# First attention layer of a fused four-layer kernel: row stacks for all sixteen heads, first scores three heads ahead, maxima in the rows one head sooner

### What is the reference?

```python
x = x + _L0_attn_ref(_layernorm(x, axis=-1), wq, wk, wv, wo)

def _L0_attn_ref(x, wq, wk, wv, wo):          # 16 heads, head width 8
    q = einsum('bsd,de->bse', x, wq) -> heads
    k = einsum('bsd,de->bse', x, wk) -> heads
    v = einsum('bsd,de->bse', x, wv) -> heads
    q, k = _rope(q), _rope(k)
    scores = q @ k.T / sqrt(8), causal mask
    o = softmax(scores) @ v
    return einsum('bsd,de->bse', o, wo)
```

### What does the change do?

The stacks hold all sixteen heads (four groups), each group with its own semaphore, so that a group of a batch waits only for the same group of the batch before. The maxima buffer goes from two heads to four. First scores run three heads ahead. The maxima of head n+1, not n, are turned and copied into the rows during head n's step. The second half of the stacks is cleared (and the rows of ones beyond the first group are set) by VectorE after its work on the first batch's q and k, and the reads of group 2 of batch 0 wait for that.

```diff
@@ -1201,11 +1201,11 @@
     PARTS = 3
     ROWS = 32 * PARTS
     BLOCK = PARTS * DH
-    KEEP = 2 * PER
+    KEEP = H
     PSLOTS = 8
     MSLOTS = 4
     assert PSLOTS * sum(unit_width_t(u) for u in range(NU)) == PROBS_COLS
-    SCORES = 2
+    SCORES = 3
     G = H // PER
 
     FIRST = ["tokens", "q", "q swapped", "k", "k swapped", "v"]
@@ -1254,7 +1254,7 @@
         causal_t = sb("causal_t", [P, P], BF16)
 
         v = [sb("v_even", [P, TB, H, 32]), sb("v_odd", [P, TB, H, 32])]
-        neg_max = sb("neg_max", [P, 2, TB])
+        neg_max = sb("neg_max", [P, MSLOTS, TB])
         rest = sb("rest", [P, TB])
         zero = sb("zero", [P, TB])
         max_parts = sb("max_parts", [P, MSLOTS, TB, PARTS], BF16)
@@ -1273,8 +1273,8 @@
                 "setup values_laid filled rotating rot_ready leading left q_parted k_parted rows_written scores_done "
                 "max_ready max_split max_turned max_rows keyed_done probs_ready inv_ready added").split())
         emptied = [sem("emptied_even"), sem("emptied_odd")]
-        stacked = [sem("stacked_even"), sem("stacked_odd")]
-        SETUP, STACKS = 10, 4
+        stacked = [sem(f"stacked_{g}") for g in range(G)]
+        SETUP, STACKS = 13, 4
         SPLIT = 4
         WRITES = PARTS * PARTS + PARTS
         READS = 2 * PARTS
@@ -1302,11 +1302,11 @@
             return head(b, n) < B * H
 
         def read_keys(eng, b, g):
-            at = g % 2 * PER
+            at = g * PER
             for i in range(PARTS):
                 eng.dma_start(k_stack[32 * i:32 * i + BLOCK, at:at + PER, :],
                               k_rows[b % 2, g * PER:(g + 1) * PER, :, :, :].rearrange(
-                                  "n j d s -> (j d) n s")).then_inc(stacked[g % 2], 16)
+                                  "n j d s -> (j d) n s")).then_inc(stacked[g], 16)
 
         with nc.Block() as block:
             @block.sync
@@ -1337,8 +1337,8 @@
                 for b in range(B):
                     half = b % 2
                     if b >= 2:
-                        for parity in range(2):
-                            sp.wait_ge(stacked[parity], (b - 1) * (G // 2) * 16 * READS)
+                        for g in range(G):
+                            sp.wait_ge(stacked[g], (b - 1) * 16 * READS)
                     for j, parted in enumerate((q_parted, k_parted)):
                         for i in range(PARTS - 1):
                             sp.wait_ge(leading, b * 4 + j * 2 + i + 1)
@@ -1347,14 +1347,16 @@
                         write_rows(half, j, PARTS - 1)
                     sp.wait_ge(rows_written, (b + 1) * 16 * WRITES)
                     for g in range(G):
-                        number, at = b * G + g, g % 2 * PER
-                        if number >= 2:
-
-                            sp.wait_ge(keyed_done, (number - 1) * PER * NU)
+                        number, at = b * G + g, g * PER
+                        if b >= 1:
+
+                            sp.wait_ge(keyed_done, (number - G + 1) * PER * NU)
+                        if number == 2:
+                            sp.wait_ge(setup, STACKS + 3)
                         for i in range(PARTS):
                             sp.dma_start(q_stack[32 * i:32 * i + BLOCK, at:at + PER, :],
                                          q_rows[half, g * PER:(g + 1) * PER, i, :, :, :].rearrange(
-                                             "n r d s -> (r d) n s")).then_inc(stacked[g % 2], 16)
+                                             "n r d s -> (r d) n s")).then_inc(stacked[g], 16)
                         if number >= 1:
                             read_keys(sp, b, g)
                     if b == 0:
@@ -1389,6 +1391,11 @@
                         act.wait_ge(left, b * 2 + j + 1)
                     act.activation(parts[:, b % 2, j, i, :], (part if i else rot)[:, j, :],
                                    ACT.Copy).then_inc(leading, 1)
+
+                def copy_maxima(number):
+                    act.wait_ge(max_turned, number + 1)
+                    act.activation(q_stack[ROWS:ROWS + PARTS, number % KEEP, :], psM[ROWS:ROWS + PARTS, :],
+                                   ACT.Copy).then_inc(max_rows, 1)
 
                 def step(b, n):
                     if b >= 1 and n == 1:
@@ -1404,9 +1411,8 @@
                             copy_values(b + 1)
                     if n in (7, 10, 13):
                         copy_sums(b, (7, 10, 13).index(n))
-                    act.wait_ge(max_turned, head(b, n) + 1)
-                    act.activation(q_stack[ROWS:ROWS + PARTS, n % KEEP, :], psM[ROWS:ROWS + PARTS, :],
-                                   ACT.Copy).then_inc(max_rows, 1)
+                    if exists(b, n + 1):
+                        copy_maxima(head(b, n + 1))
                     if n % PER == 0 and head(b, n) >= PSLOTS:
 
                         g = head(b, n) // PER - PSLOTS // PER
@@ -1425,6 +1431,7 @@
                 read_keys(act, 0, 0)
                 act.wait_ge(values_laid, 3)
                 copy_values(0)
+                copy_maxima(0)
                 for b in range(B):
                     for n in range(H):
                         step(b, n)
@@ -1437,7 +1444,7 @@
                     m = head(b, n) * NU + u
                     if u == 0 and n % PER == 0:
                         number = head(b, n) // PER
-                        pe.wait_ge(stacked[number % 2], (number // 2 + 1) * 16 * READS)
+                        pe.wait_ge(stacked[number % G], (number // G + 1) * 16 * READS)
                     if m >= 2:
 
                         pe.wait_ge(max_ready, m - 1)
@@ -1529,9 +1536,11 @@
                     for u in range(NU):
                         scores(0, n, u)
                 pe.wait_ge(values_laid, 3)
+                turn_maxima(0, 0)
                 for b in range(B):
                     for n in range(H):
-                        turn_maxima(b, n)
+                        if exists(b, n + 1):
+                            turn_maxima(*divmod(head(b, n + 1), H))
                         ahead = exists(b, n + SCORES)
                         if ahead:
                             scores(b, n + SCORES, 0)
@@ -1566,9 +1575,9 @@
 
                         pool.wait_ge(max_turned, head(b, n) - MSLOTS + 1)
                     parts_of = max_parts[:, n % MSLOTS, :, :]
-                    c(pool.tensor_tensor(parts_of[:, :, 0], neg_max[:, n % 2, :], zero[:, :], ALU.add))
+                    c(pool.tensor_tensor(parts_of[:, :, 0], neg_max[:, n % MSLOTS, :], zero[:, :], ALU.add))
                     c.wait()
-                    c(pool.tensor_tensor(rest[:, :], neg_max[:, n % 2, :], parts_of[:, :, 0], ALU.subtract))
+                    c(pool.tensor_tensor(rest[:, :], neg_max[:, n % MSLOTS, :], parts_of[:, :, 0], ALU.subtract))
                     c.wait()
                     c(pool.tensor_tensor(parts_of[:, :, 1], rest[:, :], zero[:, :], ALU.add))
                     c.wait()
@@ -1615,11 +1624,11 @@
 
                 def maxima(b, n, u):
                     m = head(b, n) * NU + u
-                    if u == 0 and head(b, n) >= 2:
-                        dve.wait_ge(max_split, (head(b, n) - 1) * SPLIT)
+                    if u == 0 and head(b, n) >= MSLOTS:
+                        dve.wait_ge(max_split, (head(b, n) - MSLOTS + 1) * SPLIT)
                     dve.wait_ge(scores_done, m + 1)
                     for i, at in UNITS[u]:
-                        last = dve.tensor_reduce(neg_max[:, n % 2, i:i + 1], psA[:, m % 2, at:at + (i + 1) * P],
+                        last = dve.tensor_reduce(neg_max[:, n % MSLOTS, i:i + 1], psA[:, m % 2, at:at + (i + 1) * P],
                                                  AX, ALU.max, negate=True)
                     last.then_inc(max_ready, 1)
 
@@ -1652,11 +1661,11 @@
 
                 c = Chain(dve, setup)
                 c(dve.memset(zero[:, :], 0.0))
-                c(dve.memset(q_stack[:, :, :], 0.0))
-                c(dve.memset(k_stack[0:ROWS, :, :], 0.0))
+                c(dve.memset(q_stack[:, 0:2 * PER, :], 0.0))
+                c(dve.memset(k_stack[0:ROWS, 0:2 * PER, :], 0.0))
                 dve.wait_ge(core.first_x_loaded, 16)
                 ln.vector(dve, 0, tokens(0), normal)
-                c(dve.memset(k_stack[ROWS:P, :, :], 1.0))
+                c(dve.memset(k_stack[ROWS:P, 0:PER, :], 1.0))
                 assert c.n == STACKS
                 core.wait_weights(dve, "L0a_first")
                 for j, kind in enumerate("qk"):
@@ -1666,6 +1675,9 @@
                     for i in range(2):
                         leave(0, j, i)
                 core.wait_weights(dve, "L0a")
+                c(dve.memset(q_stack[:, 2 * PER:KEEP, :], 0.0))
+                c(dve.memset(k_stack[0:ROWS, 2 * PER:KEEP, :], 0.0))
+                c(dve.memset(k_stack[ROWS:P, PER:KEEP, :], 1.0))
                 c(dve.tensor_copy(causal_t[:, :], w["causal_t"]))
                 dve.wait_ge(core.masks_loaded, 16)
```

### What did one profiled run look like?

One profiled execution on the slowest core, in us unless ns is written; L12 is line 12 of the kernel. 1 busy time (PEld: TensorE's weight loads), 2 busy tenths in 40 slices (PEclk: granted clock), 3 DMA queues, 4 the chain that ended last, 5 costly groups with the idle time before them and its releaser, 6 DMA issues. The chain is left out here.

```text
span 1783.4 us, 29575 instructions
## 1 busy us (share of the span) xinstructions
PE 1418.9 (80%) x10353; PEld 995.6 (56%) x10353; DVE 1033.3 (58%) x3024; ACT 810.2 (45%) x1783; POOL 367.9 (21%) x554
## 2 busy tenths in 40 slices
PE   3868896898899888978999999987964437955397
PEld 1445553465666566656667666756961216833287
DVE  5646653788776677533555555653226964446543
ACT  1646663566656565525655655544641113311111
POOL 1212221543232324110000000042053410011130
PEclk7989997899999999989999999998996658965599
DMA  4322212000000000013000000023653000020110
GB/s 134 130 80 76 76 41 83 22 22 22 22 22 21 2 23 22 2 42 122 1 1 1 1 1 1 1 72 108 172 147 150 0 1 0 1 71 9 34 30 25
DMA packets 59854, 79.94 MB, mean 45 GB/s; under 512 B 8084, under 2 KB 48702, under 8 KB 57790
## 3 DMA queue, kind: packets, MB, share of 16 engines
q1 hardware_dynamic: 56570, 71.98, 13.7%
q0 software_dynamic: 2816, 5.77, 1.1%
q10 hardware_dynamic: 324, 0.30, 0.1%
HBM read 53.53 MB, written 17.04 MB: 40 GB/s over the span
## 5 line engine op out<-in xcount | busy, mean ns | idle before, releaser
L1622 DVE TENSOR_REDUCE L0a_neg_max<-L0a_psA 128x1 f32<-128x512 f32 (+3 forms) x256 | 109.2, 485 | 77.7 <-PE L0a_psA L1448 73.5
L1416 ACT ACTIVATE arena<-L0a_psB 128x512 f32<-128x512 f32 (+1 forms) x192 | 90.7, 524 | 61.4 <-PE L0a_psB L1473 61.2
L2476 PE MATMUL L0f_psR<-arena,L0f_hT 128*128 128x512 f32 x192 | 104.4, 646 | 13.8 <-ACT L0f_hT L2350 11.1
L2290 POOL TENSOR_TENSOR L0f_qk<-L0f_qk,L0f_part 128x512 f32<-128x512 f32 x64 | 81.0, 1266 | 148.8 <-DVE L0f_part L2558 148.8
L1832 ACT ACTIVATE L1a_probs<-L1a_psS,L1a_neg_max 128x512 f32<-128x512 f32 (+3 forms) x128 | 67.2, 528 | 70.8 <-DVE L1a_neg_max L2061 70.8
L1445 PE MATMUL L0a_psA<-L0a_k_stack,L0a_q_stack 96*128 96x512 bf16 (+3 forms) x256 | 68.5, 319 | 35.8 <-DMA L0a_k_stack<-L0a_k_rows 25.7
L2547 DVE TENSOR_REDUCE L0f_norms<-L0f_squares 128x8 f32<-128x512 f32 x64 | 43.7, 683 | 73.8 <-ACT L0f_squares L2355 73.7
L1927 PE MATMUL L1a_psS<-L1a_xT,L1a_proj 128*128 128x512 f32 (+3 forms) x256 | 85.0, 454 | 0.0
L1469 PE MATMUL L0a_psB<-L0a_q_stack,L0a_k_stack 99*128 99x512 bf16 (+3 forms) x256 | 66.3, 311 | 18.0 <-ACT L0a_q_stack L1408 18.0
L2297 POOL TENSOR_TENSOR L0f_qk<-L0f_qk,L0f_inv_norm 128x512 f32<-128x512 f32 x64 | 65.3, 1042 | 69.6 <-DVE L0f_inv_norm L2580 69.6
L1817 ACT ACTIVATE L1a_proj<-L1a_psJ 128x512 f32<-128x512 f32 x128 | 77.1, 602 | 3.4 <-PE L1a_psJ L1900 2.1
(11 more groups left out here) (540 smaller groups left out, 3731.9 us busy)
## 6 DMA issues: line engine op xcount, KB each, us to landing
arena<-in_L1f_up SPq DMA_DIRECT2D x46, 258.0 KB, 2.5
arena<-in_L3f_gate_up SPq DMA_DIRECT2D x4, 1536.0 KB, 12.3
L0a_q_rows<-L0a_parts SPq DMA_DIRECT2D x36, 128.0 KB, 2.4
L0a_q_stack<-L0a_q_rows SPq DMA_DIRECT2D x48, 96.0 KB
L0a_k_stack<-L0a_k_rows SPq DMA_DIRECT2D x45, 96.0 KB
L0f_v_over<-L0f_v SPq DMA_DIRECT2D x8, 520.0 KB, 5.7
L0f_v_over<-L0f_v SPq DMA_DIRECT2D x8, 390.0 KB, 3.8
arena<-in_L1a_qkv SPq DMA_DIRECT2D x1, 3072.0 KB, 10.4
```

Source lines behind the costliest of these rows:

```text
L1416: act.activation(probs[:, n % PSLOTS, unit_at[u]:unit_at[u] + unit_width_t(u)], psB[:, u, 0:unit_width_t(u)], ACT.Exp).then_inc(probs_read ...
L1622: last = dve.tensor_reduce(neg_max[:, n % 2, i:i + 1], psA[:, m % 2, at:at + (i + 1) * P], AX, ALU.max, negate=True)
L2290: pool.tensor_tensor(at, at, part[:, n % 2, :], ALU.add).then_inc(added_swapped, 1)
L2476: last = pe.matmul(ps, hT[:, t * P:(t + 1) * P], w["wqkv"][:, l, "qkv".index(kind), :], start=True, stop=True)
```

### How long did it take before?

| | before |
|---|---|
| median of 3 runs | 1787.26 us (1782.83 to 1789.83) |
| the profiled execution | 1785.2 us, span 1783.4 us |
| TensorE matmul busy | 1418.9 us (80%) |
| VectorE busy | 1033.3 us (58%) |
| ScalarE busy | 810.2 us (45%) |
| GpSimd busy | 367.9 us (21%) |
| mean granted TensorE clock | 0.89 |

### What was expected?

The prediction took TensorE to set the pace in the first layer, up to about 290 us; 10.4 + 3.5 + 9 = 23 us off 1787.3 gave 1764 us, range 1754 to 1775.

### Did it help?

Run time went down by 0.64%.

| | before | after |
|---|---|---|
| median | 1787.26 us | 1773.5 us (1770.72 to 1779.21, 5 runs) |
| the profiled execution | 1785.2 us, span 1783.4 us | 1770.72 us, span 1768.9 us |
| last matmuls of the first layer start at | 291.66 us | 276.17 us |
| mean granted TensorE clock | 0.89 | 0.89 |

The ratio of the times is 0.9936, with a 95% interval of 0.9914 to 0.9957: faster by 0.64%, that is 11 us (8 to 15). The medians lie 13.8 us apart, the two profiled spans 14.5 us. Inside the trace the first layer alone ends 15.5 us sooner. The forecast was 23 us.

A forecast was written before the change was run, and what follows sets the result against it.

The forecast's parts named there:

- the seam: First layer, batch 0 to batch 1: TensorE's 10.4 us wait for rows from DRAM goes, plus 3.5 us from the clock.
- the lead: First layer, keyed scores: one head of lead removes 18.0 us of maxima waits, VectorE's 8.3 us wait grows; 9 us net.
- TensorE would not fall to 1.2 GHz: Behind the stall between batches TensorE ran at granted clock 0.50; without the gap, an estimated further 3.5 us gained.
- the need for sixteen heads of rows: With room for all sixteen heads, stack reads and weight loads go out before 55 us, removing the 10.4 us stall.
- the ring and the weight loads: Sync queue: batch 1's row writes issue only at 88.66 us, behind weight loads and stack reads held by the two-group ring.
- The rival: Batch 1's row writes themselves late, stall stays, memsets fully on the path: about 1796 us; slower was given 0.03.
- The memsets: VectorE's setup in the first layer: 8.7 us added, fitting into 10.37 us idle with 1.7 us to spare.
- The forecast's own way out: First layer: if VectorE's ring of score banks gives back all of the maxima's wait, the kernel takes about 1773 us.

### Why was the prediction right in its direction and wrong in its size?

The main cause of the measured outcome: the change removed one stall of the first layer, at the seam from batch 0 to batch 1, and that stall was made by the order of one queue. With nothing but the loads of later layers' weights issued earlier, the layer's last matmuls started 12.9 us sooner (278.8 us, not 291.7) and the kernel took 1776.4 us, ratio 0.9944, where the whole change gave 1773.5 us, ratio 0.9936. The rest of the change is worth about 2.6 us of layer in sum: the large stacks with their late memsets lost 1.1, and the lead (scores three heads ahead, maxima copied a head sooner) won 3.7. Each of these is a difference of two traces.

**The seam: right in mechanism, 13.9 us forecast, 12.9 measured.** The forecast was 10.4 us of wait plus 3.5 us because TensorE would not fall to 1.2 GHz behind it. In the kernel before, the granted clock was 0.50 from 100 to 106 us, behind the stall; without it, it is 1.00. What is left of the 12.9 us beside the wait is 2.5, not 3.5. What the forecast told wrongly was the need for sixteen heads of rows. It named the ring and the weight loads as one cause. The loads held the queue from 73.7 to 88.7 us, but VectorE had finished the last of batch 1's parts at 77.9 us. The ring of eight heads of rows let its last reads out at 71 to 74 us, and with the loads out of the way batch 1's rows were in time. The rival, that the parts themselves were late so that the stall would stay, is excluded: the stall vanished with only the loads moved, and also with only the larger stacks (no lead), where the layer gained 11.8 us.

**The memsets: 0 forecast, about 1 us measured.** The forecast let the memsets of the other half of the stacks fit into 10.37 us of idle VectorE with 1.7 us to spare. Their durations were right, 8.7 us for three. But the 10.37 us end only with the result of the first scores, and TensorE starts these after VectorE's last setup instruction. In the kernel before:

```profile
24.67 0.48 DVE L1676 MEMSET X<- 128x512 f32 x1
34.80 0.59 PE L1445 MATMUL L0a_psA<-L0a_k_stack,L0a_q_stack 96*128 96x512 bf16 x1 [15.28 <-DMA L0a_k_stack<-L0a_k_rows]
```

That last instruction ends at 25.15 us, so the room was 34.80 - 25.15 = 9.65 us, 0.95 more than the memsets, and there are 2.09 us of idle time ahead of them (0.38, 0.37 and 1.34). The first scores started at 35.57 us and not at 34.80. The large stacks without the lead ended 1.1 us behind the kernel with only the loads moved; that all of it is the memsets is not shown, as the two also differ in their buffers and in when rows are read. The Trainium skill, page "VectorE: DVE Perf Modes", section "Zero memsets can be issued as uint32 (trn2)", says that a memset costs one cycle for each element whatever its type, and that zeros of two bytes can be written four bytes at a time. The trace agrees: 2048 uint32 zeros (4096 bf16) took 1.76 us, 6144 bf16 ones 5.18 us, 0.86 and 0.84 ns for each element written.

**The lead: 9 us forecast, 3.7 us measured. This is the step that failed.** The forecast took the 18.0 us that keyed scores waited for the copied maxima, expected the wait for the score banks (8.3 us) to grow, and kept half, which puts the growth at 9 us. On the row that it was read from, the matmuls', that wait grew by 14.5, to 22.8 us, which leaves 18.0 - 14.5 = 3.5 us. With the stacks but no lead the layer ended at 279.9 us, with the lead at 276.2. The weight loads' row shows the same exchange: without the lead it waits 25.3 us for the copied maxima and 20.9 for the score banks, with it 1.1 and 45.8, so 46.2 and 46.9 us in sum. Each head has three units of first scores in two banks. The third can't start until VectorE has read the first one, and in TensorE's order it stands right behind the keyed scores' first unit. Before, the wait for the copied maxima came ahead of it and covered part of that same time. Once it was gone, TensorE reached the third unit sooner and stood there.

Two comparisons show that this wait took the gain. With shortened maxima (each over 128 columns alone) the lead is worth 23.5 us of layer (270.6 to 247.1) instead of 3.7; this would fit VectorE's amount of work as well as its latency. With whole maxima, VectorE's work unchanged, one keyed unit issued ahead of the waiting one takes the step from 2.40 to 2.06 us, the layer to 257.1 us and the kernel to 1752.7 us, ratio 0.9827. So it is the place of the wait in TensorE's order, not VectorE's amount of work.

**The forecast's own way out.** It said that the kernel would take about 1773 us if the score banks' wait gave back all of the maxima's wait. That is close to what happened, but that 1773.5 us was measured is partly luck: in the traces the seam gave less than forecast, the memsets cost something and the lead still gave 3.7, 15.5 us in sum, while the ratio puts the whole gain at 8 to 15 us.

**What the two rows are worth.** Neither TensorE row gives the price of a wait. The matmuls' row shows too little: a matmul is shown 0.38 us long (start 86.69 us) when the next one starts 0.22 us later, so the time shown covers the start of the wait behind it. The weight loads' row shows too much: the load for the matmul of 86.91 us was done at 86.80, and the gap of that row counts from there. For the one wait they show 0.24 and 0.57 us, and the order change won 0.34. In sum the order change took 11.2 us off the wait for the score banks on the matmuls' row (22.8 to 11.6), 28.8 on the weight loads' (45.8 to 17.0), and 19.1 off the layer. The Trainium skill, page "Perfetto Trace Analysis", section "Identifying the Most-Contended Engine", says that the matmul's busy share is no good measure of how near the engine is to its limit, because matmuls are pipelined, and to use the weight loads' busy share beside the work done. That is about busy shares; for waits, the order change puts the price between the two rows. Shortening the maxima gave 29.1 us of layer, more than the wait for the score banks fell on either row (16.1 and 26.0), but it also shortened VectorE's work for everything behind it.

**What stays open.** The runs don't say which part of the lead, the third head of first scores or the sooner copy, gives the 3.7 us. Nor do they say what the order change would give without the lead, so its 19.1 us can't be called the lead's lost gain. The layer ended 15.5 us sooner, the ratio says 8 to 15 us for the whole, with the lead's part too small to be seen in the whole times; whether the later layers give a part back can't be told within the spread of the runs.

### What carries over to other kernels?

Before you buy buffers for a late transfer, list what its queue issues ahead of it: here 21 loads that only later layers needed, some 200 us on, stood in front of the rows of the next batch for 15 us, and moving them did all that doubling the stacks did. When a change removes a wait on an in-order engine, look at the next semaphore in that engine's own order and compute when it would be met; if work whose own waits are already met can stand in between, place it there in the same change. And read TensorE's waits on both of its rows, and take neither for a price: here a change that took 11.2 us of wait off one row and 28.8 off the other won 19.1.

### What did the runs show of the hardware beyond what was expected?

The first rise of the clock was moved by the change. Before, the granted clock was 0.50 from 45 to 51.3 us and 0.99 from there to 56.5; after, it was 0.50 up to 56.5:

```profile
51.30:56.50 5.20, 4.78 (x40) 2.85 (x39) 2.86 (x8) 4.07 (x9) 1.63 (x8) 0.99 0.05 15
```

```profile
51.30:56.50 5.20, 5.09 (x30) 3.32 (x31) 2.85 (x8) 2.35 (x5) 1.11 (x6) 0.50 0.88 259
```

(The first line is of the kernel before, the second of the one after.) In both kernels TensorE had come out of a 2.12 us wait for the maxima ahead of the rise, at 47.4 us before and at 51.4 us after. In the same 5.2 us it started 40 matmuls at 2.4 GHz and 30 at 1.2 GHz. The longer start explains little of it: with the stacks and their late memsets but no lead, where the first scores start at 35.49 us, the mean of the stretch is 0.83, that is a rise at about 53.1 us:

```profile
51.30:56.50 5.20, 4.92 (x38) 3.17 (x35) 3.04 (x8) 3.59 (x8) 1.02 (x5) 0.83 0.80 230
```

Most of the shift came with the lead, in one trace of each kernel. No term of the forecast had it, and its cost was not measured by itself.
